# Decays and beta moved to the PSUM evictions, and two batches prepared side by side, in a chunked delta-rule kernel

**Trace summary.** One profiled execution on the slowest core, in us unless ns is written; L12 is line 12 of the kernel. 1 busy time (PEld: TensorE's weight loads), 2 busy tenths in 40 slices (PEclk: granted clock), 3 DMA queues, 4 the chain that ended last, 5 costly groups with the idle time before them and its releaser, 6 DMA issues.

```text
span 933.7 us, 28078 instructions
## 1 busy us (share of the span) xinstructions
PE 629.2 (67%) x11031; PEld 537.9 (58%) x11031; DVE 615.7 (66%) x1571; ACT 368.4 (39%) x824; POOL 467.3 (50%) x547
## 2 busy tenths in 40 slices
PE   0560365554368788887789969996697387997950
PEld 0540254453257667666578857885576256886840
DVE  5899869566843335656667647887588677874731
ACT  3270254522122123223366636563455145554530
POOL 3139242282444333744485770566725767276614
PEclk9775557855555666756599979999699589998985
DMA  7116000300000000000123432332222123334512
GB/s 224 19 46 203 0 3 1 92 5 3 1 4 4 5 5 5 4 16 19 56 91 93 132 96 75 96 99 71 76 80 59 43 78 114 94 112 115 145 57 59
DMA packets 81809, 58.35 MB, mean 62 GB/s; under 512 B 9996, under 2 KB 76306, under 8 KB 81428
## 3 DMA queue, kind: packets, MB, share of 16 engines
q1 hardware_dynamic: 69652, 36.35, 13.7%
q0 software_dynamic: 8192, 16.79, 5.9%
q10 hardware_dynamic: 3840, 3.42, 1.2%
HBM read 28.22 MB, written 28.31 MB: 61 GB/s over the span
## 4 chain that ended last, share of the span: by engine, by line
POOL 27%; PE 24%; issue 20%; DVE 11%; DMA 2%; ACT 1%; POOLq 0%; DVEq 0%; ACTq 0%
POOL xs L829 11%; POOL yg L896 9%; PE quad L1150 9%; PE bank L1150 2%; PE quad L1396 2%; PE bank L1322 2%; DVE xres L1844 2%; PE quad L1370 2%; PE quad L1372 1%; PE quad L1371 1%; DVE xres L1601 1%; POOL rstd L804 1%; POOL early_w L752 1%; DMA yg<-yd,idx 1%; PE bank L1381 1%
## 5 line engine op out<-in xcount | busy, mean ns | idle before, releaser
L896 POOL DMA_INDIRECT yg<-yd,idx x128 | 127.8, 999 | 93.2 <-DMA yd<-ysb 40.8
L829 POOL DMA_INDIRECT xs<-hrow,idx x128 | 132.5, 1035 | 39.1 <-issue 35.9
L1370 PE MATMUL quad<-w_hi,hi 128*128 x184 | 85.0, 462 | 36.8 <-DVE vact L1896 29.1
L1396 PE MATMUL quad<-w2t,hmt 128*128 x736 | 109.4, 284 | 0.6 <-ACT ysb L1129 0.6
L1116 ACT ACTIVATE gs<-quad 128x256 f32<-128x256 f32 x184 | 70.4, 385 | 88.2 <-PE quad L1372 88.2
L1396 PEld LDWEIGHTS quad<-w2t,hmt 128*128 128x128 f32 x736 | 98.5, 195 | 0.9 <-issue 0.8
L1770 DVE STREAM_TRANSPOSE state<-quad 128x64 f32<-128x64 f32 x128 | 31.9, 250 | 96.5 <-PE quad L1150 95.3
L1896 DVE TENSOR_SCALAR vact<-quad 128x256 f32<-128x256 f32 x184 | 72.7, 419 | 25.1 <-ACT gs L1116 24.3
L1150 PE MATMUL quad<-step,state 32*32 32x48 f32 x2048 | 68.1, 258 | 14.4 <-issue 9.0
L1150 PE MATMUL quad<-pkx,ex_u 32*32 32x48 f32 x2048 | 69.3, 256 | 10.4 <-issue 10.4
L1372 PE MATMUL quad<-w_hi,lo 128*128 x184 | 75.8, 412 | 0.0
(11 more groups left out here) (264 smaller groups left out, 1534.4 us busy)
## 6 DMA issues: line engine op xcount, KB each, us to landing
xb<-xs SPq DMA_DIRECT2D x92, 128.0 KB, 2.5
yd<-ysb SPq DMA_DIRECT2D x92, 128.0 KB, 1.9
xs<-zeros SPq DMA_DIRECT2D x11, 512.0 KB, 2.9
xc<-in_L_attn_a_out_dram SPq DMA_DIRECT2D x2, 1024.0 KB
w1n<-in_L_ffn_dense_w_dram ACTq DMA_DIRECT2D x1, 2048.0 KB, 14.0
xs<-hrow,idx POOLq DMA_INDIRECT x128, 2.2
yg<-yd,idx POOLq DMA_INDIRECT x128
out_dram<-xres SPq DMA_DIRECT2D x8, 256.0 KB, 2.5
```

Source lines behind the costliest of these rows:

```text
L829: pool.indirect_dma_start(xs[ROWS_AT[s]], bass.IndirectOffsetOnAxis(idx[s][:, k, t:t + 1], 0), hrow[:, tile + t, :], None).then_inc(sem(f" ...
L896: pool.indirect_dma_start(yg[c % 2][:, k, q, :], None, yd[ROWS_AT[s]][0:2 * stage_pairs(s) * P, :], bass.IndirectOffsetOnAxis(idx[s][:, k, ...
L1370: pe.matmul(bank[2 + k][:, :], hi[n % 2][:, k, :], high, start=True, stop=False)
L1396: pe.matmul(dest, hmt[n % 2][:, k, c, :], w2_of[:, expert, c, :].rearrange("p a d -> p (a d)"), start=(c == 0), stop=False)
```

**Starting point.**

| | before |
|---|---|
| time, median of 3 runs | 935.32 us (934.21 to 936.23) |
| the profiled execution: time, span | 935.45 us, 933.7 us |
| PE busy, share of the span | 629.2 us, 67% |
| DVE busy | 615.7 us, 66% |
| POOL busy | 467.3 us, 50% |
| ACT busy | 368.4 us, 39% |
| granted PE clock, mean | 0.76 |

**Computes.**

```python
rk = xh / jnp.maximum(jnp.linalg.norm(xh, axis=-1, keepdims=True), 1e-12)   # 8 heads of width 16
wk = ...                                              # rk, one position later
v = (x @ W_write.T) * beta;  wk_beta = wk * beta      # beta = sigmoid(x @ W_beta.T)
A = -(wkb_c @ swapaxes(wk_c)) * L_mask                # L_mask[i, j] = gamma ** (i - j), i >= j
A = where(strict_lower, A, 0)
for i in range(1, C): A[i] += A[i] @ A                # solve of a triangular system in each chunk
A = A + I
v_c = A @ v_c;  wk_cum = A @ (wkb_c * decay_exp)
for each chunk:                                       # the scan
    attn = rk_i @ swapaxes(wk_i) * L_mask
    v_new = v_i - wkc_i @ S
    o_i = rk_i * decay_exp @ S + attn @ v_new
    S = chunk_total * S + swapaxes(wk_i * dw) @ v_new
```

**Patch.** The two batches' preparations are interleaved on every engine: the second batch's rows are normalized while the first batch's key products run. Row statistics come from `bn_stats`; ACT applies the norm. DVE's sums go straight into `att`, without decay; `tri` is formed from `att` with minus beta, and the solve works without decay. The decays (and, for t, beta) are applied as scales when the transposed units leave PSUM: kb and kd come from one transposed unit, the r and p units leave in 128-column pieces on ACT, the t units in 128-column pieces on DVE. POOL forms the products of distances 2, 4, 6, 8 and 10, and no longer `early_w`, which ACT writes. All 16 early rounds follow the first batch's t units. The residual's layer norm goes to POOL at the scan's tile 0 and to ACT, tile by tile, in the scan.

```diff
@@ names and places
-        diag = sb("chunk", "diag", [NC, 2, C, H])
-        diag_n = sb("chunk", "diag_n", [NC, C, H])
-        beta = sb("chunk", "beta", [NC, C, H])
-        bgam = sb("chunk", "bgam", [NC, C, H])
+        beta = sb("chunk", "beta", [NC, H, C])
+        neg_beta = [sb("chunk", f"neg_beta{b}", [NC, C, H]) for b in range(B)]
+        beta_t = [sb("chunk", f"beta_t{b}", [P, NC]) for b in range(B)]
...
+        sq1 = sb("square", "sq1", [NC, C + 1, D])
+        products = [sb("products", f"products{i}", [NC, C, D]) for i in range(2)]
...
-        ORDER = ("v", "kb", "kd", "r", "p", "t")
-        UNITS = 4 * len(ORDER)
+        UNIT_ORDER = (("v", 0), ("k", 0), ("r", 0), ("v", 1), ("r", 1), ("p", 0), ("t", 0), ("k", 1), ("p", 1), ("t", 1))
+        UNITS = 4 * len(UNIT_ORDER)
...
+        POOL_PRODUCTS = (2, 4, 6, 8, 10)
+        LATE_ROWS = 9
@@ gpsimd
             def early_round(r):
-                if r < NT:
...
-                    pool.tensor_tensor(early_w[(r - 1) % 2][:, :, :, :], over_pair(vk[:, 0, early_tile(r - 1), 1, :]), mask,
-                                       ALU.mult).then_inc(sem("early_w"), 1)
+                if r == 0:
+                    pool.wait_ge(sem("l2_even"), BEFORE_EARLY // 2)
+                    pool.wait_ge(sem("l2_odd"), BEFORE_EARLY // 2)
...
+                pool.tensor_tensor(early_t[r % 2][:, :, :, :], over_pair(tt[:, 0, early_tile(r), :]), mask,
+                                   ALU.mult).then_inc(sem("early_t"), 1)
+            def key_products(k):
+                b, delta = k // len(POOL_PRODUCTS), POOL_PRODUCTS[k % len(POOL_PRODUCTS)]
+                rows = C + 1 - delta
...
+                pool.tensor_tensor(products[k % 2][:, 0:rows, :], xc[b][:, delta:C + 1, :], xc[b][:, 0:rows, :],
+                                   ALU.mult).then_inc(sem("products"), 1)
...
             for b in range(B):
+                pool.wait_ge(sem("keys"), b + 1)
+                first = len(POOL_PRODUCTS) * b
+                key_products(first)
+                key_products(first + 1)
...
                 for delta in range(1, C + 1):
...
-                        link(pool.tensor_tensor(diag_n[:, 0:low, :], g[:, 0:low, :],
-                                                neg_power[:, delta:delta + 1, :].to_broadcast([NC, low, H]), ALU.mult))
-                        pool.tensor_tensor(diagonal(tri, delta, low), diag_n[:, 0:low, :], beta[:, delta:C, :],
+                        low = C - delta
+                        pool.tensor_tensor(diagonal(tri, delta, low), diagonal(att, delta - 1, low), neg_beta[b][:, delta:C, :],
                                            ALU.mult).then_inc(sem("tri_diag"), 1)
-                    pool.tensor_tensor(diagonal(att, delta - 1, rows), g[:, 0:rows, :],
-                                       power[:, delta - 1:delta, :].to_broadcast([NC, rows, H]),
-                                       ALU.mult).then_inc(sem("diag_used"), 1)
-                    if b and EARLY_SPLIT + delta in EARLY_ROUNDS:
-                        early_round(EARLY_SPLIT + delta)
-                    if not b:
+                    if delta in POOL_PRODUCTS[:-2]:
+                        key_products(first + POOL_PRODUCTS.index(delta) + 2)
+                    if b:
+                        early_round(delta - 1)
+                    else:
                         fold_row(delta)
...
-            pool.wait_ge(sem("ln_var"), 1)
-            pool.tensor_tensor(rstd[:, :], var[:, :], half[:, :], ALU.pow).then_inc(sem("ln_rstd"), 1)
...
+                if t == 0:
+                    pool.wait_ge(sem("ln_var"), 1)
+                    power_of(rstd[:, :], var[:, :], half[:, :], "ln_rstd")
@@ scalar
             def early_round(r):
...
+                    for k in range(2):
+                        ins = act.activation(early_w[r % 2][:, :, k, :], uw_bank.rearrange("p (n k d) -> p n k d", n=CPT, k=2)[:, :, 1, :],
+                                             ACT.Copy, scale=pair_mask[:, k, 0:1])
...
+            def normalize(b, rows):
+                act.wait_ge(sem("chunk_shift"), b + 1)
+                for i in range(rows):
+                    ins = act.activation(xc[b][:, i, :], xc[b][:, i, :], ACT.Identity, scale=r17[b][:, i:i + 1], bias=m17[b][:, i:i + 1])
+                ins.then_inc(sem("normed"), 1)
...
+            def evacuate_units(kind, b):
+                for q in range(4):
+                    unit = unit_of(kind, b, q)
                     act.wait_ge(sem("l2_mm"), unit + 1)
-                    act.activation(l2_dest(unit), l2_bank(unit), ACT.Copy).then_inc(sem("l2_odd" if unit % 2 else "l2_even"), 1)
+                    if kind == "v":
+                        ins = act.activation(l2_dest("v", b, q), l2_bank(unit), ACT.Copy)
+                    elif kind == "k":
+                        act.activation(l2_dest("kb", b, q), l2_bank(unit), ACT.Copy, scale=decays[:, 2 * C:2 * C + 1])
+                        if b and q == 0:
+                            act.wait_ge(sem("diag"), products_done(2 * len(POOL_PRODUCTS) - 1))
+                        ins = act.activation(l2_dest("kd", b, q), l2_bank(unit), ACT.Copy, scale=decays[:, C - 1:C])
+                    else:
+                        at = C if kind == "r" else 0
+                        for x in range(4):
+                            i = at + 4 * q + x
+                            ins = act.activation(l2_dest(kind, b, q)[:, x, :], l2_bank(unit)[:, x, :], ACT.Copy, scale=decays[:, i:i + 1])
+                    ins.then_inc(unit_free(unit), 1)
+            chunk_std(0)
+            normalize(0, LATE_ROWS)
...
+            act.activation(sq[:, :, :], xc[0][:, :, :], ACT.Square).then_inc(sem("sq"), 1)
+            chunk_std(1)
+            evacuate_hx(0)
+            head_std(0)
+            make_beta(0)
+            normalize(1, C + 1)
...
+            act.activation(sq1[:, :, :], xc[1][:, :, :], ACT.Square).then_inc(sem("sq"), 1)
+            evacuate_v(0)
+            turn_beta(0)
+            evacuate_hx(1)
+            make_beta(1)
+            act.wait_ge(sem("decays"), 1)
+            head_std(1)
+            evacuate_units("v", 0)
+            evacuate_v(1)
+            turn_beta(1)
+            copy_keys(0)
+            evacuate_units("k", 0)
+            evacuate_weights(range(0, n_w2))
+            evacuate_units("r", 0)
+            evacuate_units("v", 1)
+            evacuate_units("r", 1)
+            evacuate_units("p", 0)
+            evacuate_weights(range(n_w2, n_w2 + n_w1))
+            for r in EARLY_ROUNDS[:6]:
+                early_round(r)
+            copy_keys(1)
+            for r in EARLY_ROUNDS[6:]:
+                early_round(r)
+            evacuate_units("k", 1)
+            evacuate_units("p", 1)
...
+                if exists(t - 1):
+                    act.wait_ge(sem("res_scale"), 1)
+                    for tile in (t - 1, TILES // B + t - 1):
+                        ins = act.activation(xres[:, tile, :], xres[:, tile, :], ACT.Identity, scale=res_scale[:, tile:tile + 1],
+                                             bias=res_shift[:, tile:tile + 1])
+                    ins.then_inc(sem("res_ready"), 1)
@@ tensor
+            turn_units("p", 0)
+            pe.wait_ge(sem("w1_folded"), 1)
+            turn_weights(range(n_w2, n_w2 + n_w1))
+            turn_units("t", 0)
+            pe.wait_ge(sem("v_src"), 8)
+            for r in EARLY_ROUNDS:
+                early_round(r)
+            turn_units("k", 1)
+            turn_units("p", 1)
+            turn_units("t", 1)
@@ vector
+            def diagonal_sums(b, delta):
+                rows = C + 1 - delta
+                if delta in POOL_PRODUCTS:
+                    k = len(POOL_PRODUCTS) * b + POOL_PRODUCTS.index(delta)
+                    dve.wait_ge(sem("products"), k + 1)
+                    terms = products[k % 2]
+                else:
+                    terms = sq
...
                     link(dve.tensor_tensor(sq[:, 0:rows, :], xc[b][:, delta:C + 1, :], xc[b][:, 0:rows, :], ALU.mult))
...
-                dve.tensor_tensor(turned[0], keys[:, 0:C, :, :], over_width(bgam[:, :, :], C), ALU.mult).then_inc(sem("kb_src"), 1)
...
-                dve.tensor_tensor(turned[1], keys[:, 0:C, :, :], over_width(power[:, C + 1:2 * C + 1, :], C), ALU.mult).then_inc(sem("kd_src"), 1)
...
+                dve.tensor_reduce(diagonal(att, delta - 1, rows), terms[:, 0:rows, :].rearrange("p i (h d) -> p i h d", h=H),
+                                  AX, ALU.add).then_inc(sem("diag"), 1)
...
+            def evacuate_solved(b):
...
+                    for x in range(4):
+                        i = 4 * q + x
+                        ins = dve.scalar_tensor_tensor(out=l2_dest("t", b, q)[:, x, :], in0=l2_bank(unit)[:, x, :], scalar=decays[:, i:i + 1],
+                                                       in1=beta_t[b][:, :], op0=ALU.mult, op1=ALU.mult)
...
+            chunk_statistics(0)
```

(172 more changed lines are left out.)

203 lines of the change are left out of this document (88 added, 115 removed).

**Estimate beforehand.** The preparation ahead of the scan, carried by DVE and then limited by ACT's evictions, was to end 61 us earlier, at 200 us; 935 - 61 + 3 (norm in the scan) = 877 us, range 856 to 903.

**Outcome.** Faster: a run takes 5.5% less time than it did.

The changed kernel takes 884.32 us (median of 4 runs, 878.68 to 886.88) against 935.50 us before (4 runs): the ratio is 0.945, with a 95% interval from 0.942 to 0.947. The profiled execution took 886.07 us.

A forecast was written before the change was run, and what follows sets the result against it.

The forecast's parts named there:

- The rest, some 674 us, stays: Everything after the scan's first step is formed (260.9 us before the change): about 674 us, taken to stay unchanged.
- First products to 76 us: First batch on DVE: products from 33 to 76 us, solve to 95; ACT's evictions delay t to about 117.
- The vector engine loses five products per batch: DVE's key products: five fewer per batch, saving less than 8 us each because long POOL and DVE products partly alternate.
- Second products to 156 us, solve to 172: Second batch on DVE, after t leaves at about 117: products until 156 us, solve until 172 us.
- The early rounds take 3 us each and end at 168 us: Early rounds beside the second batch's products and solve: 3 us each, finished at 168 us.
- tiles after the rounds: Second batch's k, p and t units, after the solve at 172 us: out by 187 us.
- the scan's start-up: Between the last k, p and t units at 187 us and the scan's start: lasts until 200 us.
- The norm inside the scan may give back 3 us: POOL's residual norm, moved into the scan: may cost 3 us of the 61 us gained earlier.
- The way to end slower that was named: Early rounds follow the second solve at 3.6 us each: scan starts at 270, time about 944 us; chance of slower 0.03.

**Why the prediction was right, and the term that was too small.**

The forecast was 877 us, within 856 to 903; 884.3 us was measured. Its direction, the stage (the preparation, which ends where the scan over the chunks begins) and most of its schedule held.

**What made the gain.** The main cause is that decays and beta are applied as scales when transposed tiles leave PSUM, so that the key sums are written once, straight into place, with what came with it: the scalar engine's share of the early rounds and of the normalization, row statistics by `bn_stats`, and the early rounds all in one place (they multiply out the first batch's solved systems, tile by tile). With that group alone, and with key products all on the vector engine, batches in turn and the residual's norm ahead of the scan, the kernel took 904.2 us against 936.2: 32 of the 51 us. By the start of the scan it is 24.6 of 48.2 us; the rest of that 32 lies in the scan, which ran 7 us shorter in that run at a granted clock of 0.67 instead of 0.63, and isn't put down to the change. Where inside the group the gain comes from was not tried piece by piece and is read from the traces. The second batch's products fall from 81.4 to 42.5 us: 24.2 us of waits for GpSimd and about 15 us of scaling passes are gone. In the trace of the kernel before, GpSimd served an early round between any two diagonals of that stretch, and the sums went at the pace of the rounds, one in 3.1 to 3.8 us from 188 us on. Of the 63 us by which these products end earlier only 24.6 reached the scan, since the rounds now end the stage: their end moved by 28 us, from 221.0 to 192.6. That the order of the rounds would have gained as much without the scales is not ruled out. The second part of the gain is the residual's norm, moved into the scan: putting it back alone cost 17.5 us at the scan's start and 19.4 us in all. The other two parts are worth next to nothing: all products back on the vector engine gave 881.7 us, the batches in turn 888.1 us, and in both the scan started 2 us later. The four parts add up to 46 of the 48 us at the scan's start.

**Where the rest of the vector engine's gain went.** It has less to do, but waits that were not there before took part of that back: 10.5 us for the first batch's solved tiles, which stand behind the scalar engine's evictions, 16.6 us before the second solve, and 16.0 us before the last tiles leave. The end of the stage is now set by the tensor engine's early rounds and the evictions behind them.

Point by point, as the forecast put it:

- *The rest, some 674 us, stays.* Right: 672.8 us before, 671.6 after.
- *First products to 76 us, then the scalar engine limits, and the first solved tiles leave at 117 and not 95.* Right: products to 75.3 us, a wait of 10.5 us, tiles out at 115.7 us.
- *The vector engine loses five products per batch, though not for their full 8 us, since long products of the two engines take turns.* The taking of turns was right: an addition in the first solve took 4.31 us beside a GpSimd product and 0.36 us without it. Counting the loss as a gain was not: undone alone it cost no time. The Trainium skill, "SBUF — State Buffer", section "SBUF: two separate sides", says that the port pair which VectorE (in operations with two SBUF inputs, like this one) and GpSimd share is an exclusive lock held for the whole instruction; the trace agrees, by these two durations.
- *Second products to 156 us, solve to 172.* Products to 151.0 us; the solve ended at 183.3 us, behind a wait of 16.6 us, because GpSimd writes the last diagonals between the early rounds. That did not matter: 8.5 us of other work put in front of this solve moved its start by 0.8 us and left the time where it was (886.3 us).
- *The early rounds take 3 us each and end at 168 us.* **This is the term that was too small.** They took 3.8 us each and ended at 185.8 us, 18 us later, and everything behind them moved along: 13.8 us behind the 172 at which the forecast let the last tiles begin. Two further terms nearly cancel: tiles after the rounds 18.5 us for 15, the scan's start-up 8.5 us for 13. So the scan began at 212.7 us, not at 200. The forecast gives no working for its 3 us. What it missed are the tensor engine's stops of 1.3 to 2.2 us after every 128 matmuls or so with their weight loads: 20.9 us of the 64.2 that the rounds took. With one of the two products in each round issued twice, the rounds took 30.7 us longer and the whole kernel 918.7 us, where a hand-over limit would have hidden the extra work. A smaller part is a wait for GpSimd in the first rounds, 9.3 us in all; where it was absent, with the scales at the exits alone, the rounds still took 3.6 us each. The kernel before already showed it: there ten rounds took 36.7 us (179.8 to 216.5), 3.7 us each with stops of the same kind (1.84 us at 183.5), and 3.6 us is what the forecast used in its own slower case.
- *The norm inside the scan may give back 3 us.* Nothing of it shows: with the norm ahead of the scan the time from the scan's start on was 670.3 us, with it inside 671.6 us.

The total missed by 7.3 us where the stage missed by 12.7. That is in part luck: 3 of the 5.4 us between them are the norm's, which did not appear, and the rest is less than the 8 us by which executions of the changed kernel differ.

The way to end slower that was named, early rounds standing behind the second solve instead of beside it, did not come about: they started at 121.6 us and ran beside the second products.

**What to carry to other kernels.**

When tiles leave PSUM anyway, a scale on the eviction is nearly free (1.14 to 1.16 us against 1.08 for 512 columns, about 1.26 in four pieces with a scale each), while scaling passes of their own cost 15 us a batch, and the chain through a second engine, which also served the early rounds, 24 us of waits. After such a cut, find out which engine ends last before shortening the old one further: products handed to GpSimd and the overlap of the two batches moved busy time and no end. A piece that the chain of waits names may have a second leg of equal length beside it; moving it away then brings nothing.

**What the hardware showed that was not expected.**

In the long runs of 32x32 matmuls TensorE stopped for 1.3 to 2.2 us after every 128 pairs or so of a matmul and its weight load, inside a product, with no semaphore that the profile shows. With 2,048 such instructions more, the instruction queue carried eight packets more (102 for 94), one for each 256, which is the same 128 pairs.

The Trainium skill, "Runtime: NRT & Kernel Launch", section "Instruction fetch mechanics", says that instruction memory is refilled in blocks of 256 instructions and that crossing a block is mostly hidden. The block size agrees with these packets. If the stops are these crossings, which their spacing suggests and no run tried by itself, they are not hidden here: 128 matmuls take 1.7 us, and a stop about as much.
